# Exponentials and maxima that read two PSUM banks per instruction

### What is the reference?

```python
# attention, per block of 128 tokens; 16 heads of 8 features
q = layernorm(x) @ Wq.T + bq
k, v = ctx @ Wk.T + bk, ctx @ Wv.T + bv
attn = softmax(q_h @ k_h.T * 8 ** -0.5)      # each head: 128 x 128
x = x + concat_h(attn @ v_h) @ Wo.T + bo
# feed-forward, one expert e per token
y = layernorm(x)
e = argmax(y @ Wr + br)
out = x + gelu(gelu(y @ W1[e] + b1[e]) @ W2[e] + b2[e]) @ W3[e] + b3[e]
```

### What was edited?

The eight PSUM banks are declared as three tensors of two banks and two of one bank, at the same places. Each exponential and each maximum now reads a pair of banks, 1024 elements per partition, waits for the products of both and raises its semaphore by 2. A block has two of each in place of four. The maxima of the second bank move ahead of some small VectorE steps, those of the fourth likewise. What TensorE waits for is written as before, in counts of banks.

```diff
--- before.py
+++ after.py
@@ -139,7 +139,10 @@
             XB = sb("XB", [P, NU, D], where=ffn)
             OUT = sb("OUT", [P, NU, D], where=ffn)
 
-        ps = [ctx.enter_context(nc.psum_tensor(f"bank{k}", [P, 512], F32)) for k in range(8)]
+
+        two = [ctx.enter_context(nc.psum_tensor(f"bank{k}", [P, 1024], F32)) for k in range(3)]
+        one = [ctx.enter_context(nc.psum_tensor(f"bank{k}", [P, 512], F32)) for k in range(6, 8)]
+        ps = [two[k // 2][:, (k % 2) * 512:(k % 2 + 1) * 512] for k in range(6)] + [one[0][:, :], one[1][:, :]]
         psT, psS, psX1, psA = ps[0:4], ps[4:6], ps[6], ps[7]
         ps1, ps2, psY, psX = ps[0:2], ps[2:4], ps[6], ps[5]
 
@@ -601,11 +604,12 @@
                 W(act, "shT_ps", n + 1)
                 nc.scalar.copy(Sh[:, n % 2, :].bitcast(F32R), psX1[:, P:2 * P]).then_inc(S["shT_sb"], 1)
 
-            def exponentials(n, t):
-                W(act, "st_ps", 4 * n + t + 1)
-                if t == 0:
+            def exponentials(n, h):
+
+                W(act, "st_ps", 4 * n + 2 * h + 2)
+                if h == 0:
                     W(act, "pv_ps", n - 1)
-                A(Ex[:, n % 2, t * 512:(t + 1) * 512], psT[t][:, :], ACT.Exp, scale=SCALE).then_inc(S["exp_done"], 1)
+                A(Ex[:, n % 2, h * 1024:(h + 1) * 1024], two[h][:, :], ACT.Exp, scale=SCALE).then_inc(S["exp_done"], 2)
 
             def heads_out(n):
 
@@ -663,15 +667,13 @@
             for i in range(FIRST, NB):
                 if seq(i):
                     exponentials(i, 0)
-                    exponentials(i, 1)
                 if seq(i - 3):
                     heads_out(i - 3)
                 if seq(i + 1):
                     shift_out(i + 1)
                 early(i)
                 if seq(i):
-                    exponentials(i, 2)
-                    exponentials(i, 3)
+                    exponentials(i, 1)
                 if seq(i - 1):
                     sums_out(i - 1)
                 late(i)
@@ -738,13 +740,14 @@
 
                 dve.wait_ge(S[name], done[name])
 
-            def maxima(n, t):
-                W(dve, "s_ps", 4 * n + t + 1)
-                if t == 0:
+            def maxima(n, h):
+
+                W(dve, "s_ps", 4 * n + 2 * h + 2)
+                if h == 0:
                     W(dve, "shT_ps", n - 1)
-                V.tensor_reduce(NM[:, n % 2, 32 * t:32 * t + NJ],
-                                (psT[0], psT[1], psS[0], psS[1])[t][:, :].rearrange("p (a b) -> p a b", b=P),
-                                axis=AX.X, op=ALU.max, negate=True).then_inc(S["max_done"], 1)
+                V.tensor_reduce(NM[:, n % 2, 64 * h:64 * h + 64].rearrange("p (t c) -> p t c", c=32)[:, :, 0:NJ],
+                                two[2 * h][:, :].rearrange("p (t a b) -> p t a b", t=2, b=P),
+                                axis=AX.X, op=ALU.max, negate=True).then_inc(S["max_done"], 2)
 
             def norm_sums(i):
                 for m in first_norm(i):
@@ -866,8 +869,6 @@
                     places(rp, 1)
                 if rc is not None:
                     choice(rc, 1)
-                if seq(i + 2):
-                    maxima(i + 2, 1)
                 if rp is not None:
                     places(rp, 2)
                 if rc is not None:
@@ -876,7 +877,7 @@
                     norm2_sums(i - 4)
                 norm_sums(i)
                 if seq(i + 2):
-                    maxima(i + 2, 2)
+                    maxima(i + 2, 1)
                 if rp is not None:
                     places(rp, 3)
                 if rc is not None:
@@ -884,8 +885,6 @@
                 if seq(i - 4):
                     norm2_means(i - 4)
                 norm_means(i)
-                if seq(i + 2):
-                    maxima(i + 2, 3)
                 if rc is not None:
                     choice(rc, 4)
                 if pair_if(i, 5) is not None:
```

### Where does the old version spend its time?

One profiled execution on the slowest core, in us unless ns is written; L12 is line 12 of the kernel. 1 busy time (PEld: TensorE's weight loads), 2 busy tenths in 40 slices (PEclk: granted clock), 3 DMA queues, 4 the chain that ended last, 5 costly groups with the idle time before them and its releaser, 6 DMA issues.

```text
span 336.5 us, 11120 instructions
## 1 busy us (share of the span) xinstructions
PE 314.1 (93%) x3627; PEld 265.9 (79%) x3627; DVE 202.0 (60%) x650; ACT 207.4 (62%) x597; POOL 213.7 (64%) x359
## 2 busy tenths in 40 slices
PE   8769999999999999999998899999999999999980
PEld 8645767777777777777776689998999999999970
DVE  2073777777878888888788665486344443444410
ACT  2126777787676786777865855555656666566630
POOL 5775367766888989989974377856434445344441
PEclk9976999999999999999999999999999999999995
DMA  4999940000000100101011311223212122121100
GB/s 138 279 384 406 381 74 2 2 2 3 3 18 18 37 31 18 36 19 33 31 49 51 96 66 56 81 87 103 65 55 64 48 70 60 56 70 44 51 11 1
DMA packets 19166, 26.07 MB, mean 77 GB/s; under 512 B 3206, under 2 KB 14343, under 8 KB 19121
## 3 DMA queue, kind: packets, MB, share of 16 engines
q1 hardware_dynamic: 16336, 19.04, 18.3%
q0 software_dynamic: 2784, 6.45, 5.4%
HBM read 17.85 MB, written 7.95 MB: 77 GB/s over the span
## 4 chain that ended last, share of the span: by engine, by line
PE 79%; POOL 5%; issue 4%; DVE 3%; DMA 2%; SPq 2%; ACT 2%; POOLq 1%; ACTq 0%; DVEq 0%
PE bank L551 17%; PE bank L311 10%; PE bank L385 9%; PE bank L535 8%; PE bank L368 6%; PE bank L562 4%; PE bank L318 4%; PE bank L334 3%; PE bank L430 3%; PE bank L458 2%; PE bank L437 2%; PE bank L349 2%; PE bank L431 2%; DVE NM L745 2%; POOL scratch L1103 2%
## 5 line engine op out<-in xcount | busy, mean ns | idle before, releaser
L745 DVE TENSOR_REDUCE NM<-bank 128x4 f32<-128x512 f32 x128 | 84.5, 674 | 28.0 <-PE bank L368 27.9
L608 ACT ACTIVATE Ex<-bank 128x512 f32<-128x512 f32 x128 | 70.6, 613 | 33.7 <-PE bank L318 33.7
L551 PE MATMUL bank<-H,W2s 128*128 128x128 f32 x624 | 76.5, 276 | 0.0
L1152 POOL DMA_INDIRECT out<-OUT,G x39 | 39.1, 1004 | 56.5 <-DVE OUT L984 52.3
L551 PEld LDWEIGHTS bank<-H,W2s 128*128 128x128 f32 x624 | 72.7, 192 | 0.0
L968 DVE COPY Ws<-WAll 128x774 f32 x39 | 22.9, 587 | 62.9 <-PE bank L562 59.3
L703 ACT ACTIVATE H<-bank,Ws 128x128 f32<-128x128 f32 x78 | 28.7, 367 | 48.0 <-PE bank L551 48.0
L694 ACT ACTIVATE H<-bank,Ws 128x128 f32<-128x128 f32 x156 | 44.5, 368 | 4.9 <-PE bank L535 2.4
L535 PE MATMUL bank<-GT,Ws 128*128 128x128 f32 x312 | 41.6, 276 | 1.6 <-ACT GT L685 1.0
L1103 POOL DMA_INDIRECT scratch<-Rows,pos x32 | 33.7, 1053 | 11.5 <-DVE pos L829 6.2
L311 PE MATMUL bank<-Qm,Kf 32*128 32x512 f32 x256 | 39.1, 669 | 0.9 <-DVE NM L745 0.9
(11 more groups left out here) (115 smaller groups left out, 502.7 us busy)
## 6 DMA issues: line engine op xcount, KB each, us to landing
G<-scratch SPq DMA_DIRECT2D x39, 128.5 KB, 2.1
W2All<-in_w SPq DMA_DIRECT2D x8, 512.0 KB, 11.0
WAll<-in_wa SPq DMA_DIRECT2D x8, 387.0 KB, 10.4
Rows<-in_x SPq DMA_DIRECT2D x7, 256.0 KB, 5.7
ctxs<-in_ctxT SPq DMA_DIRECT2D x7, 256.0 KB, 5.9
scratch<-PadTile SPq DMA_DIRECT2D x9, 128.5 KB, 11.2
out<-OUT,G POOLq DMA_INDIRECT x39, 2.4
B<-in_b SPq DMA_DIRECT2D x1, 512.0 KB, 14.1
```

The lines of the kernel that those rows point to most:

```text
L551: ins = mm(ps2[h][:, 0:P], W2s[:, u, f * D2 + h * P:f * D2 + (h + 1) * P], H1[:, u, f, :], start=(f == 0), stop=(f == 3))
L608: A(Ex[:, n % 2, t * 512:(t + 1) * 512], psT[t][:, :], ACT.Exp, scale=SCALE).then_inc(S["exp_done"], 1)
L745: V.tensor_reduce(NM[:, n % 2, 32 * t:32 * t + NJ], (psT[0], psT[1], psS[0], psS[1])[t][:, :].rearrange("p (a b) -> p a b", b=P), axis=AX. ...
L1152: G_.indirect_dma_start(out=out, out_offset=bass.IndirectOffsetOnAxis(ap=G[:, c % NG6, 2 * D:ROW].bitcast(I32), axis=0), in_=OUT[:, c % NU ...
```

### What were the times without the change?

| | |
|---|---|
| time, median of 3 runs | 339.47 us (337.6 to 339.6) |
| the profiled execution's own time | 338.25 us |
| span of its profile | 336.5 us |
| TensorE (PE) busy | 314.1 us, 93% |
| VectorE (DVE) busy | 202.0 us, 60% |
| ScalarE (ACT) busy | 207.4 us, 62% |
| GpSimd (POOL) busy | 213.7 us, 64% |
| share of TensorE in the chain that ended last | 79% |
| shares of VectorE and ScalarE in that chain | 3% and 2% |

### Faster or slower?

The kernel now needs 1.1% more time.

The kernel with the change takes 342.26 us (median of 4 executions, 341.77 to 342.85) against 338.8 us before (median of 4). The ratio is 1.0107, 95% interval 1.0075 to 1.0139: slower by 1.1%, about 3.5 us, where about 1 us less was forecast.

What follows compares the result with a forecast made beforehand. TensorE was taken to bound the attention stretch, with VectorE and ScalarE savings nearly all off the path. Odd turns under 1 us, even turns nothing and an earlier last maximum 1 us summed to about -1 us: 338.5 us, likely 335.0 to 341.5.

Steps and rivals of the forecast that it cites:

- TensorE sets the pace: Attention stretch: TensorE busy all 20.00 us; savings of some 11 us on VectorE and 6 us on ScalarE nearly all off path.
- In an odd turn the second product waited for the second exponential anyway: Score products, 16 odd turns: the first now waits too; between -0.05 and +0.05 us each, under 1 us in all.
- In the even turn there is no effect: Even turn's score products: exponentials end at 129.75, 0.31 us ahead of the products at 130.06, so no effect.
- The last maximum comes sooner: End of a block: earlier last maximum helps the transposes behind it where VectorE is late, 1 us in all.
- The way to slower: First score product, held for a pair, delays maxima and what follows 0.3 us in 16 turns: 5 us, 344 us.

### Why was the prediction wrong?

It forecast 338.5 us, about 1 us less; the kernel takes 342.26 us, ratio 1.0107. The main cause is a wait that became coarser: the first of the four score products of a turn, which needed one finished exponential, now needs a finished pair. With that wait alone put into the kernel before, every instruction keeping its size, the kernel took 342.41 us (ratio 1.013). Twenty turns in the middle of the attention then took 105.83 us, against 103.82 us before and 106.02 us after the change. These turns alternate, an odd one of 4.93 us and an even one of 5.45 us in the mean of before.

- *TensorE sets the pace and savings on VectorE and ScalarE lie off the path:* right. The maxima saved 6.7 us of busy time and the exponentials 4.2 us (at most 11 and perhaps 6 us had been estimated), and the turns came out longer, not shorter. That is 105 and 66 ns for each instruction saved. The Trainium skill, in Perfetto Trace Analysis, section Optimizing Scalar/DVE Operations, gives about 125 ns for VectorE and 51 ns for ScalarE as the overhead of an instruction on PSUM; the trace agrees within about 20 ns. The same section says that grouping helps if the engine is saturated, and that otherwise, where such engines cause bubbles on others, breaking instructions up may help. The trace fits this from the other side: the two engines were busy for 60% and 62% of the span, and grouping made bubbles on TensorE, 2.29 us idle in the twenty turns where there had been 0.05 us.
- *In an odd turn the second product waited for the second exponential anyway, so holding the first too costs between -0.05 and +0.05 us:* this step failed, and it is the main one. The pair ends about where the two exponentials ended (1.19 and 1.18 us into the turn), as assumed. But before, the first product was already under way at 1.12 us, and only three stood behind the gate, the wait for the second exponential. After, all four do. The first two start 0.14 and 0.15 us behind the end of the pair, the third at 0.27 and the fourth at 0.40 us, where the fourth had started at 0.28 us. The work behind the four begins at 1.99 us of the turn instead of 1.87. Over ten odd turns the mean went from 4.93 to 5.03 us.
- *In the even turn there is no effect, as the exponentials end 0.31 us ahead of the products:* failed too. It compared the end of the exponentials with the first of the four products, and it is the fourth that counts. The first starts at 1.48 us as before, 0.28 us behind the end of the pair, but the fourth again only 0.40 us behind that end, where before all four had started some 0.31 us behind it. So the four take 0.58 us together instead of 0.50, and the work behind them comes 0.07 us later. The even turns went from 5.45 to 5.57 us in the mean; with the wait alone to 5.55 us, so it is the same gate. That the fourth follows the gate by 0.40 us is read from the trace; why it needs that long was not tested.
- *The last maximum comes sooner and gives 1 us:* failed. With the maxima alone in pairs the twenty turns took 103.90, 104.21 and 103.76 us in three traces, 103.82 us before. In the first five turns, which are short while the pipeline fills, the pair is late instead: in one of them TensorE's next scores waited 0.68 us for it, and the five took 0.93 us more. Only beside paired exponentials were the twenty turns shorter with paired maxima, 106.02 against 106.57 us, in one trace each.
- *The way to slower, the first product held for a whole pair, 0.3 us in each of 16 turns, 344 us:* the mechanism was right, but it was held unlikely (0.14 for slower by over 1%). Its size was about 0.1 us a turn and not 0.3, and it came in odd and even turns alike. That its 344 us lies near the measured time is in part luck: three times the cost, on half the turns.

Wait and maxima together account for the turns. In the five turns of the fill, the twenty and the last six, the kernel with the wait alone loses 0.66 + 2.01 + 0.27 = 2.94 us, the one with the maxima alone in pairs 0.93 + 0.08 + 0.04 = 1.05 us in its first trace, and the change 3.66 us. An exponential over two banks shows no cost of its own: with the exponentials of the third and fourth bank alone in one instruction, of which no product ever waits for one half, the kernel took 339.1 us, ratio 1.0015 (0.9984 to 1.0047), and the twenty turns 103.92 us.

One thing stays open. Taking the pairs of exponentials out again restored the twenty turns but not the median, 341.16 us (ratio 1.0092), so the ratios of the parts do not add up to that of the change, and a further cost of the paired maxima outside these turns is not excluded. In two of that kernel's three traces TensorE waited for the first expert gather and the granted clock then fell. In the profile taken at 343.45 us that wait was 0.59 us, the clock 0.57 over 4 us, and the last six turns took 2.3 us more than in the trace of 338.35 us. But the clock fell there as well, to 0.70 over 4 us, in the trace at 338.57 us of the kernel with only the second pair of exponentials, without a wait for the gather, and its last six turns took 29.72 us against 28.17 us before. So the fall is not a cost of the paired maxima alone. Why the gather comes late, and where the executions near 341 us lose their time, was not settled.

### What carries over to other kernels?

A merged instruction here raises its semaphore once, when all of it is done. Before merging on engines that are not the bottleneck, list which waits of the bottleneck engine count the parts, and look at whether it starts work between the first part and the last. Merge the parts that no wait tells apart (here the exponentials of the third and fourth bank, 339.1 us against 338.6 us before), and price the others by when the last piece of work behind the gate can start, not by the moment at which the gate opens or the first piece starts.

### What did the runs show of the hardware?

- Four score products that are held until a gate opens start less closely than four that are not held. In the even turn of before, the four started within 0.01 us, and it took 0.43 us from the first to the work behind them (130.06 to 130.49). In the odd turn of after, where they start as the gate opens, the fourth started 0.25 us behind the first, and it took 0.65 us (125.84 to 126.49).
- One instruction of ScalarE or VectorE reads two neighbouring banks at 1037 and 1215 ns, against two of 613 and of 674 ns. By busy time a merged exponential saved 66 ns and a merged maximum 105 ns.
- Sixteen products that go round two banks and then round the other two took 0.10 us longer than the same sixteen going round all four (1.07 and 0.97 us).
- Where the attention hands over to the experts, the granted clock fell to the lower level in some executions and not in others. With the maxima alone in pairs, in the trace at 343.45 us, TensorE waited 0.59 and 0.66 us just before; the last six turns took 30.51 us, against 28.21 us in the trace without the fall, where only the wait of 0.66 us stood. With only the second pair of exponentials merged the clock fell too, behind waits of TensorE of 0.51 and 0.66 us for ScalarE and none for the gather, and the last six turns took 29.72 us.
